# GpSimd makes the biased bits of six blocks instead of four, the first polynomial product moves into the slot of the masks, and all heads give VectorE 1664 columns

## The chip, the cores and the metric

The kernel runs on one core of one Trainium2 chip. The metric is the time of one execution in device microseconds (us). A core has TensorE (PE in the profile, with PEld for its weight loads), VectorE (DVE), ScalarE (ACT), GpSimd (POOL) and SyncE (SP, which issues DMAs). They run their own instruction streams and meet at semaphores.

## The reference

One transformer layer on x of 4 x 1024 x 128, 16 heads of 8 channels. Attention is done 16 times per head ("wavelengths" w), each with the scores scaled by cos(pm)^2, and the 16 results are added with weights; then a layer norm, a router over 8 experts plus the identity with the best two kept, the experts, and a second layer norm.

```python
def wl_step(acc, wl):
    cpm, iw = wl
    m = cpm[None, :, None, None]
    scores = jnp.einsum('bhqd,bhkd->bhqk', Q * m, K * m) * SCALE
    scores = scores * jnp.cos(KERR * scores * scores)
    attn = jax.nn.softmax(scores, axis=-1)
    out = jnp.einsum('bhqk,bhkd->bhqd', attn, V)
    return (acc + out * iw, None)
...
x = _layernorm(x + attention(x))
x = _layernorm(x + ffn(x))      # softmax router, top 2 of 9, 8 experts with gelu
```

## The kernel before, in words

There are 64 heads (4 batches x 16), done one after the other, and in each 16 **waves**, one per wavelength. The scores of a head lie in `scores` as 128 partitions x 8192 columns (8 key tiles of 1024 queries), two heads deep. For each wave the exponential of scale x score is needed, and then TensorE multiplies it with the values (line 825, with the head's sums in `pv`).

**ScalarE** makes the exponentials: one ACTIVATE per wave (line 700) into `ring`, which has two slots, even waves in slot 0, odd waves in slot 1. A wave w may start only when TensorE has finished wave w-2 (semaphore `slot_free`). In the eight odd waves ScalarE leaves out the last columns (1664 in the first 16 heads, 1536 in the other 48), and **VectorE** makes the exponentials of these by bit arithmetic; its share of one odd wave is a **block**, 0 to 7 in a head. A block is: the biased bits (one multiply-add to integer, line 980 on VectorE; for blocks 2, 3, 5 and 6 line 659 on GpSimd), the two masks that cut mantissa and exponent (983 and 984), and three products of a polynomial (989, 990, 992; called here the first, second and third). TensorE multiplies the block's two parts with `vlast`, the values times two constants (832 and 840). `vlast` is made per head by GpSimd with two small operations ("the scaling", line 644); TensorE waits for them (semaphore `vh_ready`) at wave 0 of the head, ahead of all its products:

```python
if w == 0:
    pe.wait_ge(vh_ready, n + 1)
pe.wait_ge(probs_ready, W * n + w + 1 + START)
```

GpSimd's stream is in order. In a head it made the four blocks of bits and then at once the scaling for the next head. A block's bits wait for the slot in `vprobs` (two slots, so TensorE must have finished the odd wave two blocks before, line 657) and for the third product of the block before (semaphore `vexp_step`).

VectorE's stream is written out by hand for each wave (`vector_head`). Masks of a block stand at an odd wave, the products at the next even one; blocks 0 and 1 of the next head have their masks at waves 13 and 15 and their products at waves 14 and 0. Between them stand the row maxima of the next head (952, waves 0 to 3), the copies of its scores (962, waves 6 to 9), the copies of the head's sums (1005) and their normalisation (1012 to 1017).

Heads 16 to 63 run in pairs, and each pair also does one **tile** of 128 rows of the feed-forward of an earlier batch. The pair's first head ("part 1") holds the projection, the norm and the router, and at waves 12 to 15 the hidden layer (882 on TensorE, copied by VectorE at 1050); the second head ("part 2") starts with four waves, then on ScalarE the router's exponential (730) and the gelu (732) with two table loads, and later the second expert product. After head 63 a tail does the last batch's feed-forward.

Of the kernel before, what the change touches and what calls it, by code (L numbers as in the profile page):

```python
# [20 lines left out]
I32 = mybir.dt.int32  # L21
# [6 lines left out]
P = 128  # L28
# [35 lines left out]
RSQRT_SEED = float(0x5F3759DF)  # L64

# [12 lines left out]
POOL_BLOCKS = (2, 3, 5, 6)  # L78
# [5 lines left out]
EARLY_COLS, LATE_COLS = 1664, 1536  # L84
# [12 lines left out]
def build(nc, x, wq, bq, wk, bk, wv, bv, wo, bo, pm, iw, rw, rb, w1, w2, out):  # L97
# [9 lines left out]
    with ctx:  # L107
# [55 lines left out]
        pool_scale = tile_small[:, 78:78 + 2 * POOL_WAVES].rearrange("p (a w) -> p a w", a=2)  # L163
# [336 lines left out]

        def route(then, views, four, nt):
# [145 lines left out]
        def head_bits(pool, n, buf, cols=LATE_COLS):  # L647
# [6 lines left out]
            for block in POOL_BLOCKS:  # L654
                pool.wait_ge(sc_free, USES * (n + 1))
                pool.wait_ge(slot_free, SLOTS + W * n + WAVES[block - VBUFS] + 1)
                pool.wait_ge(vexp_step, share(n, block))
                apart(pool)
                nc.gpsimd.tensor_scalar(vprobs[:, block % VBUFS, 0:cols].bitcast(I32),  # L659
                                        scores[:, buf, KT - VTILES:KT, :].rearrange("p k s -> p (k s)")[:, S * VTILES - cols:S * VTILES],  # L660
                                        pool_scale[:, buf, WAVES[block] - POOL_FIRST:WAVES[block] - POOL_FIRST + 1], BITS_AT_ZERO, ALU.mult, ALU.add).then_inc(pool_bits, 1)

        def pool_main(pool):
            pool.sem_inc(slot_free, SLOTS)
            all_stored(pool)
            scale_values(pool, 0, 0)
            head_bits(pool, 0, 0, cols=EARLY_COLS)
            scale_values(pool, 1, 1)
            head_bits(pool, 1, 1, cols=EARLY_COLS)
            scale_values(pool, 2, 0)  # L670
            with pool.Fori(1, FIRST_PAIR) as i:
                head_bits(pool, 2 * i, 0, cols=EARLY_COLS)
                scale_values(pool, 2 * i + 1, 1)
                head_bits(pool, 2 * i + 1, 1, cols=EARLY_COLS)
                scale_values(pool, 2 * i + 2, 0)

            def pair_bits(i, last=False):
                n = 2 * (i + FIRST_PAIR)
                head_bits(pool, n, 0)
                scale_values(pool, n + 1, 1)  # L680
                head_bits(pool, n + 1, 1)
                if not last:
                    scale_values(pool, n + 2, 0)
            last_tile = PAIRS - FIRST_PAIR - 1
            with pool.Fori(0, last_tile) as i:
                pair_bits(i)
            pair_bits(last_tile, True)

        def scalar_main(act):
# [35 lines left out]
            with act.Fori(0, PAIRS - FIRST_PAIR) as i:  # L725
# [4 lines left out]
                nc.scalar.activation(t_ex, t_lg, ACT.Exp).then_inc(tile_exp, 1)  # L730
# [233 lines left out]
        def exponents(dve, m, block, cols, first=False):  # L964
# [62 lines left out]
        def tile_part_one_vector(dve, i, step, then):  # L1027
# [109 lines left out]
        TILE_STEPS = 54  # L1137
# [524 lines left out]
```

## Time and profile before

| | before |
|---|---|
| median of 3 runs (lowest, highest) | 6813.72 us (6811.94, 6815.97) |
| the profiled execution: its time, its span | 6811.23 us, 6809.5 us |
| mean granted TensorE clock | 0.960 |
| ScalarE busy | 6640.2 us, 98% |
| VectorE busy | 6137.6 us, 90% |
| TensorE busy | 6034.4 us, 89% |
| GpSimd busy | 508.7 us, 7% |

A row of a timeline has the start in us, the length in us, engine, line, operation, output<-inputs, the shape and the count of merged instructions; in brackets stands the idle time of the engine before it and what ended it. The granted clock is 1.0 at 2.4 GHz and 0.5 at 1.2 GHz.

### The profile page before, as it was taken

What the parts mean: (1) busy time and instruction counts of PE and PEld (TensorE: products, weight loads), DVE (VectorE), ACT (ScalarE), POOL (GpSimd) and SP (SyncE); (2) the same over time, 40 slices, a digit from 0 to 9 for tenths busy, and PEclk for the clock granted to TensorE, in tenths of its full rate; (3) what the DMA queues carried; (4) which work ended last, traced back from release to release, by engine and by line L of the source; (5) the groups of instructions that cost most, each with busy time, mean ns of one, the idle gap of its engine ahead of it and who ended that gap; (6) DMA issues with size and microseconds to landing.
All of it is one profiled execution on the core that took longest, in us unless ns stands there. A gap on an engine that the chain in (4) does not pass through costs nothing.

```text
span 6809.5 us, 124518 instructions
## 1 busy us (share of the span) xinstructions
PE 6034.4 (89%) x48580; PEld 2327.2 (34%) x48580; DVE 6137.6 (90%) x6716; ACT 6640.2 (98%) x1209; POOL 508.7 (7%) x480
## 2 busy tenths in 40 slices
PE   8888888888989889899898898989899898989988
PEld 3333332332333333333333333333333333333336
DVE  8999999998999999999999999999999999999983
ACT  6999999999999999999999999999999999999993
POOL 0000100000000000000000000000000000000000
PEclk8999999999999999999999999999999999999999
DMA  2000000000101001001010010000010100100000
GB/s 62 5 3 5 5 3 5 5 3 7 31 23 31 22 26 31 20 26 31 22 29 23 23 31 21 26 27 24 26 32 20 30 23 23 31 21 26 27 20 36
DMA packets 127704, 150.90 MB, mean 22 GB/s; under 512 B 76704, under 2 KB 96032, under 8 KB 126880
## 3 DMA queue, kind: packets, MB, share of 16 engines
q1 hardware_dynamic: 122976, 140.57, 7.2%
q8 instruction: 437, 7.16, 0.4%
q10 hardware_dynamic: 4160, 2.10, 0.1%
q14 instruction: 131, 1.07, 0.1%
HBM read 132.14 MB, written 10.49 MB: 21 GB/s over the span
## 4 chain that ended last, share of the span: by engine, by line
ACT 49%; PE 28%; issue 14%; ACTq 5%; DVE 3%; DMA 0%; SPq 0%; DVEq 0%
ACT ring L700 48%; PE pv L825 19%; ACTq L697 4%; PE sc L882 2%; PE tr L850 2%; PE pv L840 2%; PE sc L752 1%; PE tr L1448 1%; PE sc L1438 1%; ACT tile_h L732 1%; DVE ring L990 1%; ACTq L698 1%; ACT L732 0%; PE sc L789 0%; DVE vprobs L989 0%
## 5 line engine op out<-in xcount | busy, mean ns | idle before, releaser
L700 ACT ACTIVATE ring<-scores 128x6656 f32<-128x6656 f32 (+2 forms) x1023 | 6425.6, 6372 | 18.9 <-PE pv L825 12.7
L825 PE MATMUL pv<-ring,vh 128*32 128x512 f32 x29696 | 3940.3, 626 | 697.4 <-ACT ring L700 693.1
L825 PEld LDWEIGHTS pv<-ring,vh 128*32 128x32 f32 x29696 | 1003.1, 114 | 3212.0 <-issue 2036.0
L832 PE MATMUL pv<-vpower,vlast 128*32 128x512 f32 (+1 forms) x3328 | 966.4, 569 | 0.0
L992 DVE SCALAR_TENSOR_TENSOR vprobs<-ring,vprobs 128x1536 f32<-128x1536 f32 (+1 forms) x512 | 917.3, 1792 | 17.6
L989 DVE SCALAR_TENSOR_TENSOR vprobs<-ring,vprobs 128x1536 f32<-128x1536 f32 (+1 forms) x512 | 914.5, 1786 | 19.7 <-issue 10.3
L990 DVE SCALAR_TENSOR_TENSOR ring<-ring 128x1536 f32<-128x1536 f32 (+1 forms) x512 | 913.4, 1784 | 0.0
L659 POOL TENSOR_SCALAR vprobs<-scores,tile_small 128x1536 int32<-128x1536 f32 (+1 forms) x256 | 403.5, 1576 | 6061.8 <-DVE vprobs L992 3256.4
L952 DVE TENSOR_REDUCE rowmax<-sc 128x1 f32<-128x1024 f32 x512 | 601.5, 1217 | 58.4 <-PE sc L752 55.9
L962 DVE COPY scores<-sc 128x1024 f32<-128x1024 f32 (+1 forms) x504 | 591.5, 1215 | 8.7 <-PE sc L789 8.7
L840 PE MATMUL pv<-vprobs,vlast 128*32 128x512 f32 (+1 forms) x3328 | 533.4, 567 | 0.0
L983 DVE TENSOR_SCALAR ring<-vprobs 128x1536 int32<-128x1536 int32 (+1 forms) x512 | 497.8, 972 | 20.8 <-POOL vprobs L659 9.9
L984 DVE TENSOR_SCALAR vpower<-vprobs 128x1536 int32<-128x1536 int32 (+1 forms) x512 | 495.9, 968 | 0.0
L850 PEld LDWEIGHTS tr<-fold,numer 128*128 128x128 f32 x3072 | 371.8, 191 | 324.2 <-issue 321.4
L850 PE MATMUL tr<-fold,numer 128*128 128x64 f32 x3072 | 424.5, 281 | 1.9 <-DVE numer L1005 1.9
L1005 DVE COPY numer<-pv 128x512 f32<-128x512 f32 x384 | 263.2, 685 | 121.6 <-PE pv L840 86.7
L752 PE MATMUL sc<-kt_,qt 8*128 8x512 f32 x2048 | 335.7, 641 | 26.3 <-DVE rowmax L952 26.2
L789 PE MATMUL sc<-qt,kt_ 9*128 9x512 f32 x2016 | 292.9, 640 | 2.3 <-DVE qt L956 2.3
L980 DVE TENSOR_SCALAR vprobs<-scores,scales_log 128x1536 int32<-128x1536 f32 (+2 forms) x256 | 263.4, 1029 | 7.8 <-DVE tile_z L1032 6.9
L832 PEld LDWEIGHTS pv<-vpower,vlast 128*32 128x32 f32 x3328 | 256.9, 110 | 37.0 <-issue 21.4
L1012 DVE RECIPROCAL recip<-tr 128x48 f32<-128x48 f32 (+1 forms) x192 | 80.7, 420 | 191.5 <-PE tr L850 191.5
L840 PEld LDWEIGHTS pv<-vprobs,vlast 128*32 128x32 f32 x3328 | 133.7, 110 | 305.8 <-issue 303.8
(186 smaller groups left out, 2757.4 us busy)
## 6 DMA issues: line engine op xcount, KB each, us to landing
tile_w<-in_L_ffn_w SPq DMA_DIRECT2D x192, 512.0 KB, 3.8
qt<-q_scratch SPq DMA_DIRECT2D x256, 36.0 KB
kt_<-k_scratch SPq DMA_DIRECT2D x256, 36.0 KB
ring<-in_L_ffn_w SPq DMA_DIRECT2D x2, 2048.0 KB, 11.4
ring<-in_L_attn_x ACTq DMA_DIRECT2D x4, 512.0 KB, 8.0
q_scratch<-ring SPq DMA_DIRECT2D x4, 512.0 KB, 5.1
k_scratch<-ring SPq DMA_DIRECT2D x4, 512.0 KB, 5.6
v_scratch<-ring SPq DMA_DIRECT2D x4, 512.0 KB, 5.4
```

The lines of the kernel that those rows point to most:

```text
L700: nc.scalar.activation(ring[:, i % SLOTS, 0:cols], scores[:, bass.ds(n % 2, 1), :, :].rearrange("p o k s -> p (o k s)")[:, 0:cols], ACT.Ex ...
L825: last = nc.tensor.matmul(sums(g, begin, min(end, edge)), vh[:, buf, kt, window], ring[:, w % SLOTS, begin:min(end, edge)], start=(first a ...
L832: nc.tensor.matmul(sums(g, begin, end), vlast[:, buf, kt - KT + VTILES, 0, window], vpower[:, at, begin - edge:end - edge], start=False, s ...
L840: last = nc.tensor.matmul(sums(2 * qh + kt % 2, begin, end), vlast[:, buf, kt - KT + VTILES, 1, window], vprobs[:, at, begin - edge:end - ...
L850: last = nc.tensor.matmul(tr[:, 0, at * 2 * VC:(at + 1) * 2 * VC], numer[:, blk * P:(blk + 1) * P], fold[:, :], start=True, stop=True)
L952: nc.vector.tensor_reduce(rowmax[:, t:t + 1], sc[:, t % 2, :], axis=AX.X, op=ALU.max).then_inc(sc_free, 1)
L962: nc.vector.tensor_copy(scores[:, bass.ds(m % 2, 1), k, :].rearrange("p o s -> p (o s)"), sc[:, use % 2, :]).then_inc(sc_free, 1)
L983: nc.vector.tensor_scalar(mant.bitcast(I32), bits, MANTISSA, ONE, ALU.bitwise_and, ALU.bitwise_or).then_inc(vexp_step, 1)
L984: nc.vector.tensor_scalar(vpower[:, at, 0:cols].bitcast(I32), bits, EXPONENT, None, ALU.bitwise_and).then_inc(vexp_step, 1)
L989: nc.vector.scalar_tensor_tensor(probs, mant, EXP2_GAMMA, probs, ALU.add, ALU.mult).then_inc(vexp_step, 1)
L990: nc.vector.scalar_tensor_tensor(mant, mant, EXP2_ALPHA, mant, ALU.add, ALU.mult).then_inc(vexp_step, 1)
L992: nc.vector.scalar_tensor_tensor(probs, mant, EXP2_BETA, probs, ALU.add, ALU.mult).then_inc(vexp_step, 1)
```

## The change

Five things: GpSimd makes the bits of blocks 0 and 1 too, for the next head; the first product of a block follows the masks directly; ScalarE leaves out 1664 columns in all heads; the norm and the routing of a tile are written with nine fewer steps; and GpSimd's stream is put in another order, by head: the scaling of the head, the copy of the next head's scale factors, blocks 2, 3, 5, 6, and then blocks 0 and 1 of the next head.

```diff
-POOL_BLOCKS = (2, 3, 5, 6)
+POOL_BLOCKS = (0, 1, 2, 3, 5, 6)
...
-EARLY_COLS, LATE_COLS = 1664, 1536
+EARLY_COLS, LATE_COLS = 1664, 1664
...
+        def block_bits(pool, n, buf, block, cols):
+            pool.wait_ge(sc_free, USES * (n + 1))
+            if not (isinstance(n, int) and n == 0 and block < VBUFS):
+                read = W * n + WAVES[block - VBUFS] if block >= VBUFS else W * (n - 1) + WAVES[block - VBUFS]
+                pool.wait_ge(slot_free, SLOTS + read + 1)
+            if not (isinstance(n, int) and n == 0 and block == 0):
                 pool.wait_ge(vexp_step, share(n, block))
...
+        def pool_head(pool, n, buf, cols=LATE_COLS, ahead=None, more=True):
+            scale_values(pool, n, buf)
+            if more:
+                head_scales(pool, n + 1, 1 - buf)
+            for block in POOL_BLOCKS[VBUFS:]:
+                block_bits(pool, n, buf, block, cols)
+            for block in POOL_BLOCKS[:VBUFS]:
+                if more:
+                    block_bits(pool, n + 1, 1 - buf, block, cols if ahead is None else ahead)
...
+            head_scales(pool, 0, 0)
+            for block in POOL_BLOCKS[:VBUFS]:
+                block_bits(pool, 0, 0, block, EARLY_COLS)
+            pool_head(pool, 0, 0, EARLY_COLS)
...
             nc.vector.tensor_scalar(vpower[:, at, 0:cols].bitcast(I32), bits, EXPONENT, None, ALU.bitwise_and).then_inc(vexp_step, 1)
+            probs = vprobs[:, at, 0:cols]
+            dve.wait_ge(vexp_step, base + STEPS_OF[block] - 3)
+            nc.vector.scalar_tensor_tensor(probs, mant, EXP2_GAMMA, probs, ALU.add, ALU.mult).then_inc(vexp_step, 1)
 
         def polynomials(dve, m, block, cols):
             base, probs, mant = share(m, block), vprobs[:, block % VBUFS, 0:cols], ring[:, 1, KT * S - cols:KT * S]
-            dve.wait_ge(vexp_step, base + STEPS_OF[block] - 3)
-            nc.vector.scalar_tensor_tensor(probs, mant, EXP2_GAMMA, probs, ALU.add, ALU.mult).then_inc(vexp_step, 1)
+            dve.wait_ge(vexp_step, base + STEPS_OF[block] - 2)
...
-                layer_norm(then, tile_z[:, :], tile_x1[:, :], 1, t_norm, dve).then_inc(tile_x1_made, 1)
+                tile_norm(then, tile_z[:, :], tile_x1[:, :], dve).then_inc(tile_x1_made, 1)
...
-        TILE_STEPS = 54
+        TILE_STEPS = 45
```

GpSimd, the last pair of heads (62 and 63), before: the copy of the scale factors (`tile_small<-scales_log`), the bits (`vprobs<-scores`) of blocks 2, 3, 5, 6, and the scaling for head 63 (`vlast<-vh`).

```order
L651 COPY tile_small<-scales_log 128x9 [waits pool_bits]
L659 TENSOR_SCALAR vprobs<-scores,tile_small 128x1536 [waits vexp_step,slot_free,pool_scaled,sc_free]
L659 TENSOR_SCALAR vprobs<-scores,tile_small 128x1536 [waits vexp_step,sc_free,slot_free] x3
L644 TENSOR_SCALAR vlast<-vh 128x2x8 [waits v_loaded]
L644 TENSOR_SCALAR vlast<-vh 128x2x8
L651 COPY tile_small<-scales_log 128x9 [waits pool_bits]
```

The same place of the changed kernel:

```order
L677 TENSOR_SCALAR vlast<-vh 128x2x8 [waits v_loaded]
L677 TENSOR_SCALAR vlast<-vh 128x2x8
L684 COPY pool_scale<-scales_log 128x13 [waits pool_bits]
L697 TENSOR_SCALAR vprobs<-scores,pool_scale 128x1664 [waits pool_scaled,vexp_step,sc_free,slot_free]
L697 TENSOR_SCALAR vprobs<-scores,pool_scale 128x1664 [waits vexp_step,sc_free,slot_free] x5
L677 TENSOR_SCALAR vlast<-vh 128x2x8 [waits v_loaded]
L677 TENSOR_SCALAR vlast<-vh 128x2x8
```

The scaling for head 63 has moved from behind block 6 of head 62 to behind block 1 of head 63, which is the last of the five merged rows of bits.

VectorE, waves 14 to 15 of a part 2, before: the third product of the next head's block 0, the copy of the head's sums, then bits and masks of the next head's block 1.

```order
L992 SCALAR_TENSOR_TENSOR vprobs<-ring,vprobs 128x1536 [waits vexp_step]
L1003 REGISTER_ALU
L1004 REGISTER_ALU [waits slot_free]
L1005 COPY numer<-pv 128x512 [waits tr_full]
L980 ISA [waits sc_free,slot_free]
L980 TENSOR_SCALAR vprobs<-scores,scales_log 128x1536
L982 REGISTER_ALU
L983 TENSOR_SCALAR ring<-vprobs 128x1536 [waits vexp_step]
L984 TENSOR_SCALAR vpower<-vprobs 128x1536
```

The same place of the changed kernel:

```order
L1038 SCALAR_TENSOR_TENSOR vprobs<-ring,vprobs 128x1664 [waits vexp_step]
L1049 REGISTER_ALU
L1051 COPY numer<-pv 128x512 [waits tr_full,slot_free]
L1016 REGISTER_ALU
L1027 TENSOR_SCALAR ring<-vprobs 128x1664 [waits pool_bits]
L1028 TENSOR_SCALAR vpower<-vprobs 128x1664
L1030 REGISTER_ALU
L1031 SCALAR_TENSOR_TENSOR vprobs<-ring,vprobs 128x1664 [waits vexp_step]
```

The masks of block 1 now wait for GpSimd (`pool_bits`) where VectorE's own operation stood, and the first product (line 1031) stands behind them.

## Rows read from the trace of the kernel before

**Rows 1.** The page's first part: busy us, share of the span, instructions.
```profile
PE 6034.4 (89%) x48580; PEld 2327.2 (34%) x48580; DVE 6137.6 (90%) x6716; ACT 6640.2 (98%) x1209; POOL 508.7 (7%) x480
```
**Rows 2.** Groups by shape: count, busy us, mean ns, idle before, what ended it.
```profile
L700 ACT ACTIVATE ring<-scores 128x8192 f32<-128x8192 f32 x391 | 2747.5, 7027 | 13.7 <-PE pv L825 12.7
L700 ACT ACTIVATE ring<-scores 128x6656 f32<-128x6656 f32 x384 | 2206.2, 5745 | 4.5 <-PE pv L840 4.1
L700 ACT ACTIVATE ring<-scores 128x6528 f32 x120 | 676.5, 5637 | 0.0
L989 DVE SCALAR_TENSOR_TENSOR vprobs<-ring,vprobs 128x1536 f32<-128x1536 f32 x384 | 672.9, 1752 | 17.6 <-issue 10.3
L983 DVE TENSOR_SCALAR ring<-vprobs 128x1536 int32<-128x1536 int32 x384 | 366.9, 956 | 18.6 <-POOL vprobs L659 9.9 <-issue 2.1
L989 DVE SCALAR_TENSOR_TENSOR vprobs<-ring,vprobs 128x1664 f32<-128x1664 f32 x128 | 241.6, 1887 | 2.2
L980 DVE TENSOR_SCALAR vprobs<-scores,scales_log 128x1536 int32<-128x1536 f32 x192 | 194.5, 1013 | 7.5 <-DVE tile_z L1032 6.9
L983 DVE TENSOR_SCALAR ring<-vprobs 128x1664 int32<-128x1664 int32 x128 | 130.9, 1022 | 2.2
```
**Rows 3.** Windows: us, busy of PE, PEld, DVE, ACT, POOL (instructions), PEclk, DMA share, GB/s.
```profile
3039.59:3247.27 207.68, 188.77 (x1534) 71.99 (x1530) 192.20 (x220) 207.57 (x37) 15.06 (x14) 0.97 0.09 26
...
3128.70:3132.00 3.30, 3.30 (x16) 0.88 (x20) 2.92 (x12) 3.30 (x1) 0.00 (x0) 0.50 0.00 0
...
3230.00:3233.60 3.60, 3.60 (x34) 0.95 (x33) 3.57 (x5) 3.60 (x1) 0.00 (x0) 1.00 0.63 154
```
**Rows 4.** GpSimd's timeline at four places.
```profile
57.01 0.58 POOL L644 TENSOR_SCALAR vlast<-vh 128x16 f32<-128x16 f32 x2 [48.85 <-DMA vh<-v_scratch]
...
1038.84 2.27 POOL L644 TENSOR_SCALAR vlast<-vh 128x16 f32<-128x16 f32 x2
...
1083.33 1.66 POOL L659 TENSOR_SCALAR vprobs<-scores,tile_small 128x1664 int32<-128x1664 f32 x1 [42.21 <-PE pv L840]
...
6629.81 1.55 POOL L659 TENSOR_SCALAR vprobs<-scores,tile_small 128x1536 int32<-128x1536 f32 x1 [11.43 <-PE pv L840]
```
**Rows 5.** VectorE's timeline at four places.
```profile
70.63 1.89 DVE L992 SCALAR_TENSOR_TENSOR vprobs<-ring,vprobs 128x1664 f32<-128x1664 f32 x1
...
1039.11 1.02 DVE L983 TENSOR_SCALAR ring<-vprobs 128x1664 int32<-128x1664 int32 x1
1040.04 1.02 DVE L984 TENSOR_SCALAR vpower<-vprobs 128x1664 int32<-128x1664 int32 x1
...
3223.72 1.23 DVE L1050 COPY tile_h<-sc 128x1024 f32<-128x1024 f32 x1 [1.71 <-PE sc L882]
...
6631.47 0.96 DVE L983 TENSOR_SCALAR ring<-vprobs 128x1536 int32<-128x1536 int32 x1 [4.16 <-POOL vprobs L659]
```
**Rows 6.** TensorE's timeline: last products of a head, first ones of the next.
```profile
64.77 6.33 PE L825 MATMUL pv<-ring,vh 128*32 128x512 f32 x32 [3.63 <-ACT ring L716]
...
1072.85 3.64 PE L825 MATMUL pv<-ring,vh 128*32 128x512 f32 x32 [1.86 <-ACT ring L700]
...
1081.98 1.06 PE L840 MATMUL pv<-vprobs,vlast 128*32 128x128 f32 x8
...
3053.11 5.50 PE L825 MATMUL pv<-ring,vh 128*32 128x512 f32 x32 [3.82 <-ACT ring L700]
...
3128.70 5.26 PE L825 MATMUL pv<-ring,vh 128*32 128x512 f32 x32 [2.43 <-ACT ring L700]
...
3227.07 1.03 PE L840 MATMUL pv<-vprobs,vlast 128*32 128x512 f32 x6
...
3230.02 3.64 PE L825 MATMUL pv<-ring,vh 128*32 128x512 f32 x32
```
**Rows 7.** ScalarE's timeline, at the start and in a late pair.
```profile
91.85 37.50 ACT L700 ACTIVATE ring<-scores 128x8192 f32<-128x8192 f32 x6 [8.04 <-PE pv L825]
...
3247.27 0.20 ACT L730 ACTIVATE tile_small<-tile_small 128x9 f32<-128x9 f32 x1
```

More of the change, by code:

```diff
@@ L64 @@
 RSQRT_SEED = float(0x5F3759DF)
+HALF_SEED = RSQRT_SEED - 2.0 ** 30 - 2.0 ** 22
 LOG2E = float(np.log2(np.e))
@@ L499, in layer_norm, with tile_norm, tile_route, pick @@
             return last
+        def tile_norm(then, src, dst, dve):
+            stats, mv, half_, y_, t_ = t_norm
+            then(nc.vector.bn_stats(stats[:, 0, :], src))
+            apart(dve)
+            then(nc.vector.bn_aggr(mv[:, 0, :], stats[:, 0, :]))
+            then(nc.vector.tensor_scalar(half_, mv[:, :, 1], EPS, -0.5, ALU.add, ALU.mult))
+            then(nc.vector.tensor_scalar(y_.bitcast(I32), half_.bitcast(I32), -0.5, HALF_SEED, ALU.mult, ALU.add))
+            for _ in range(3):
+                then(nc.vector.scalar_tensor_tensor(t_, y_, y_, half_, ALU.mult, ALU.mult))
+                then(nc.vector.scalar_tensor_tensor(y_, t_, 1.5, y_, ALU.add, ALU.mult))
+            return nc.vector.tensor_scalar(dst, src, mv[:, 0, 0:1], y_, ALU.subtract, ALU.mult)
+        def tile_route(then):
+            lg, ex, pr, eq, oh, oh2, gates = (a[:, 0, :] for a in t_route)
+            m4, s4, r4 = t_four
+            def pick(dst, src):
+                then(nc.vector.tensor_reduce(m4, src, axis=AX.X, op=ALU.max))
+                then(nc.vector.scalar_tensor_tensor(eq, src, m4, rank[:, :], ALU.is_equal, ALU.mult))
+                then(nc.vector.tensor_reduce(m4, eq, axis=AX.X, op=ALU.max))
+                then(nc.vector.tensor_scalar(dst, eq, m4, None, ALU.is_equal))
+            then(nc.vector.tensor_reduce(s4, ex, axis=AX.X, op=ALU.add))
+            then(nc.vector.reciprocal(r4, s4))
+            then(nc.vector.tensor_scalar(pr, ex, r4, None, ALU.mult))
+            pick(oh, pr)
+            then(nc.vector.scalar_tensor_tensor(lg, oh, -2.0, pr, ALU.mult, ALU.add))
+            pick(oh2, lg)
+            then(nc.vector.tensor_tensor(oh, oh, oh2, ALU.add))
+            then(nc.vector.tensor_tensor(gates, oh, pr, ALU.mult))
         def route(then, views, four, nt):
@@ L665, in pool_main @@
             all_stored(pool)
[L666 to L683, printed above, removed]
+            head_scales(pool, 0, 0)
+            for block in POOL_BLOCKS[:VBUFS]:
+                block_bits(pool, 0, 0, block, EARLY_COLS)
+            pool_head(pool, 0, 0, EARLY_COLS)
+            pool_head(pool, 1, 1, EARLY_COLS)
+            with pool.Fori(1, FIRST_PAIR - 1) as i:
+                pool_head(pool, 2 * i, 0, EARLY_COLS)
+                pool_head(pool, 2 * i + 1, 1, EARLY_COLS)
+            pool_head(pool, H - 2, 0, EARLY_COLS)
+            pool_head(pool, H - 1, 1, EARLY_COLS, LATE_COLS)
             last_tile = PAIRS - FIRST_PAIR - 1
             with pool.Fori(0, last_tile) as i:
-                pair_bits(i)
-            pair_bits(last_tile, True)
+                n = 2 * (i + FIRST_PAIR)
+                pool_head(pool, n, 0)
+                pool_head(pool, n + 1, 1)
+            pool_head(pool, NH - 2, 0)
+            pool_head(pool, NH - 1, 1, more=False)
         def scalar_main(act):
@@ L1042, in tile_part_one_vector @@
                 then(nc.vector.tensor_tensor(t_lg, tr[:, 1, 3 * P:3 * P + NR].rearrange("p (t r) -> p t r", r=NR), over_tiles(rb_sb, 1), ALU.add))
-                then(nc.vector.tensor_reduce(t_four[0], t_lg, axis=AX.X, op=ALU.max))
-                nc.vector.tensor_tensor(t_lg, t_lg, wide(t_four[0], 1), ALU.subtract).then_inc(tile_logits_made, 1)
+                nc.vector.tensor_reduce(t_four[0], t_lg, axis=AX.X, op=ALU.max, negate=True).then_inc(tile_logits_made, 1)
         def copy_hidden(dve, i, k):
@@ L1053, in tile_gates @@
             dve.wait_ge(tile_exp, i + 1)
-            route(then, t_route, t_four, 1)
+            tile_route(then)
             then(nc.vector.scalar_tensor_tensor(tile_z[:, :], tile_x1[:, :], t_route[6][:, 0, NE:NE + 1], tile_x1[:, :], ALU.mult, ALU.add))
@@ L1070, in tile_finish @@
             dve.wait_ge(tile_stored, 16 * i + START)
-            layer_norm(then, tile_z[:, :], tile_out[:, :], 1, t_norm, dve).then_inc(tile_done, 1)
+            tile_norm(then, tile_z[:, :], tile_out[:, :], dve).then_inc(tile_done, 1)
         def vector_head(dve, n, i=None, part=0, then=None, more=True, carried=True, cols=LATE_COLS, ahead=None):
```

18 lines of the change are left out of this document (8 added, 10 removed).

## The prediction

> **What bounds the kernel now.** I read the page's busy times first: ScalarE works through 98% of the span, VectorE 90%, TensorE 89%, GpSimd 7% [rows 1]. Then the groups by shape: ScalarE's waves of 6656 columns are 384 of 5.745 us, with 4.5 us of idle time ahead of all of them together, and those of 8192 columns have 13.7 us, most of it at the start [rows 2]. One late pair of heads says the same: ScalarE is busy 207.57 of 207.68 us [rows 3]. So every microsecond taken from ScalarE counts in full, as long as no other engine comes late; and every wait put on ScalarE counts in full too. Behind it VectorE has 192.20 us and TensorE 188.77 in the same window, so their reserve is 15 to 19 us in a pair, spread over many places. Where it is thinnest is at the change of heads, which I read on TensorE's timeline [rows 6].
>
> **What the change takes off ScalarE.** In 48 heads the eight odd waves fall from 6656 to 6528 columns: 5.745 to 5.637 us [rows 2], 384 x 0.108 = 41.5 us. This is the whole direct gain; the first 16 heads have these columns already.
>
> **What it does to VectorE.** A block of 1664 instead of 1536 columns costs 0.135 us more in each of three products and 0.066 in each of two masks [rows 2], 0.54 in all, 8.6 us for the 16 blocks of a late pair. The bits of blocks 0 and 1 go, 4 x 1.013 = 4.05 us [rows 2]. The net is 4.5 us a pair; the nine small steps of a tile that go make it less, and I leave them out. The first product in the slot of the masks is moved, not added. All of this is hidden as long as VectorE's reserve of 15.5 us in a pair holds; the price if it doesn't is a rival below. TensorE's products with 128 more columns run beside others in its four column groups: the odd wave's last row is 1.03 us long at 1536 columns and 1.06 at 1664 [rows 6], 0.03 x 384 = 12 us, all beside ScalarE's waves; I count nothing, since TensorE waits for ScalarE elsewhere in every head [rows 6].
>
> **What it adds: a wait at each change of heads.** GpSimd's stream is in order, and the scaling of a head's values now stands behind the bits of that head's block 1. These bits wait for the slot that TensorE reads in wave 15 of the head before. And TensorE waits for the scaling ahead of wave 0. Before, the scaling was made some five waves earlier (1038.84, where the next head begins on TensorE at 1072.85 [rows 4, 6]), and nobody waited for it. Now there is a chain TensorE, GpSimd, TensorE at 63 changes of heads. I price it from E, the end of the last product of a head.
>
> GpSimd's start: a last product that begins at 1081.98 and takes 1.06 ends at 1083.04, and bits that waited for it start at 1083.33 [rows 4, 6], so 0.29. The bits of 1664 columns take 1.66 [rows 4]: done at E + 1.95. VectorE, which waits for them, starts its masks 0.11 later (6629.81 + 1.55 to 6631.47) [rows 4, 5]. The scaling starts in the same moment. Alone its two operations take 0.58 [rows 4]; where VectorE's masks began 0.27 us into it they took 2.27 and ended at 1041.11, with the second mask (1040.04 + 1.02 = 1041.06) [rows 4, 5]. So GpSimd stands still while the two masks run. Here the masks begin 0.11 us after the bits, so I take the row of 2.27: with 0.1 for the signal TensorE starts wave 0 at about E + 4.1; the bounds are E + 2.6 (0.58) and E + 4.4.
>
> The length of wave 0's product is 3.64 us after a wait of 1.86, but 5.26 after one of 2.43 and 5.50 after one of 3.82 [rows 6]. The granted clock says why: 0.50 (1.2 GHz) in the first 3.3 us of the wave at 3128.70, 1.00 (2.4 GHz) through the one at 3230.02, which no wait preceded [rows 3]. A wait of 4 us lies beyond all three, so I take 5.3: wave 0 ends at E + 9.4; bounds E + 6.3 (3.64) and E + 9.9. ScalarE's wave 2 needs that end, since it writes the same slot.
>
> - **The first 16 changes** (heads 0 to 16). TensorE sits idle for 1.86 us from E to 1072.85, where wave 0's exponentials are there [rows 6]; wave 1 takes 5.64 [rows 2]; so ScalarE wants wave 2 at E + 7.5 and waits 1.9. Bounds 0 and 2.4. Times 16: 30 us (0 to 38).
> - **Part 2 to part 1** (23 changes). Here the idle time from E to wave 0 is 2.43 [rows 6]; wave 2 is wanted at E + 8.05 and waits 1.4; bounds 0 and 1.9. Times 23: 32 us (0 to 44).
> - **Part 1 to part 2** (24 changes). E is 3227.07 + 1.03 = 3228.10, but the hidden layer follows and wave 0 began at 3230.02 [rows 6]. GpSimd's bits wait here for VectorE: the copy of a hidden slice begins at 3223.72 [rows 5], two products of 1.89 follow it, so block 0 is done at about 3228.7 and the bits at 3230.5. VectorE then copies the last hidden slice, so the scaling runs alone (0.58) and TensorE starts at 3231.2, 1.2 late. ScalarE's wave 2 is followed back from the router's exponential, which follows wave 3 at 3247.27 [rows 7]: less 5.75 and 7.03 [rows 2], less the 0.2 that two shorter odd waves save, wave 2 is wanted at 3234.3. Wave 0 ends at 3234.85 at the higher level and at 3236.5 at the lower: a wait of 0.5 or 2.2; up to 3 if VectorE comes later and the masks meet the scaling here too. I take 1.3, nearer to the higher level, as the wait is short. Times 24: 31 us (7 to 72).
> - **The start.** The first scaling now stands behind block 1 of head 0, whose bits wait for block 0's last product at 72.5 [rows 5]. With 0.7 for the slower bits of block 0, 1.9 for those of block 1 and 2.2 for the scaling, TensorE's first wave starts at 77.3 instead of 64.77 [rows 6], 12.5 later; but ScalarE's wait of 8.04 a little later [rows 7], which is for the row maxima behind block 1, is then covered. 4 us (0 to 12.5).
>
> Sum: -41.5 + 30 + 32 + 31 + 4 = +55.5. On the profiled execution's 6811.2 that is 6866.7; the median of the runs lies 2.5 above that execution, so 6869 us.
>
> **Rivals.**
> 1. *The wait stays hidden and the gain shows: 6788.* One mechanism: wave 0 runs at the higher level after its wait. Then it takes 3.64, and from E + 3.86 or sooner it ends before ScalarE wants it in the first two kinds of change; part 1 to part 2 costs 0.5 x 24 = 12, the start 4: -41.5 + 16 = -25.5. For it: the row with a wait of 1.86 and 3.64. Against it: 2.43 and 3.82, both slow [rows 6].
> 2. *VectorE becomes the bound: 6922.* If its idle 15.5 us of a pair are all waits that stay, a pair lasts 192.2 + 4.5 + 15.5 = 212.2 instead of 207.7: 24 x 4.5 = +108. For it: VectorE is 93% busy in the pair [rows 3]. Against it: its idle time is mostly spent waiting for TensorE, and shrinks when VectorE is late.
> 3. *The scaling waits for the first product too: 6943.* The second scaling operation misses the gap behind the masks and stands still through the product of 1.89 us that now follows them at once: 1.9 x 39 changes = +74 on the forecast. Against it: at 1038.84 it ended with the masks although the first product followed there also. The Trainium skill, "SBUF — State Buffer", section "Who interferes with whom", has a rule for this: a VectorE operation with two inputs in SBUF shuts out a GpSimd operation that reads SBUF, and whichever starts first holds the ports to its end. By that rule the masks' part agrees with rows 4 and 5, and the product would hold GpSimd off as well if it got in first.
> 4. *The change doesn't take the columns off ScalarE's path: 6910.* The shorter odd waves give nothing back because TensorE's end of part 1 sets the pace there; the forecast without its gain. Against it: only 4.1 us of ScalarE's idle time are put down to the odd waves' last product [rows 2].
>
> **How the numbers follow.** Chances: forecast 0.72, rival 1 0.12, rival 2 0.07, rival 3 0.05, rival 4 0.04. The time is the forecast's, 6869. The range, 6800 to 6925, lets the waits fall to about a quarter of their sum or grow by half; it leaves out rivals 1 and 3 and holds rivals 2 and 4. The forecast's own range is 6830 to 6915. A measurement of this kernel can tell about 0.2% from no change, 13.6 us. Faster by more than that needs rival 1 or waits at their lower bounds: 0.11. Within it: the sums at a half: 0.08. Slower: 0.81.
>
> **What would show it.** Right: the scaling's two operations start behind the bits of block 1 at each change of heads and end with VectorE's masks; TensorE's wave 0 has 3 to 4.5 us of idle time ahead of it, ended by GpSimd, and is 5 us long or more; ScalarE has a wait of 1 to 2.5 us ahead of wave 2, some 63 times, for the product of wave 0; its odd waves are all 5.64; GpSimd's bits are 384. Wrong: no wait on ScalarE at wave 2 (rival 1), waits on ScalarE in the middle of heads that go back to VectorE's third product or row maxima (rival 2), scaling that ends with the first product (rival 3). The forecast is off most easily in the level at which wave 0 runs, 1.7 us at each change.

## The result and the profile after

The changed kernel takes **7022.93 us** (median of 4 runs, 7019.39 to 7023.98) against 6813.98 for the kernel before beside it: a ratio of 1.0307, 95% interval [1.0295, 1.0320]. The forecast of 6869 and its range up to 6925 were too low. The span of the profiled execution grew from 6809.5 to 7020.8 us.

The page's first part, which answers [rows 1]: ScalarE is busy 27.8 us less, and 211 us more pass.

```profile
PE 6099.3 (87%) x50116; PEld 2480.3 (35%) x50116; DVE 6239.6 (89%) x6372; ACT 6612.4 (94%) x1209; POOL 845.8 (12%) x608
```

The groups by shape, as in [rows 2] (count, busy us, mean ns, idle before, what ended it). ScalarE's waves are now line 744, TensorE's product with the ring 869, the third part's product 884.

```profile
L744 ACT ACTIVATE ring<-scores 128x8192 f32<-128x8192 f32 x391 | 2747.9, 7028 | 162.3 <-PE pv L869 160.0
L744 ACT ACTIVATE ring<-scores 128x6528 f32<-128x6528 f32 x392 | 2210.1, 5638 | 9.8 <-PE pv L884 9.8
...
L744 ACT ACTIVATE ring<-scores 128x8192 f32 x120 | 843.0, 7025 | 54.3 <-PE pv L869 52.9
L744 ACT ACTIVATE ring<-scores 128x6528 f32 x120 | 676.4, 5637 | 31.5 <-PE pv L884 31.5
```

The odd waves have fallen to 5.638 us as forecast. In their place stand 258 us of idle time ahead of ScalarE's waves, nearly all for TensorE. The list of waits (us in total, times, longest) says what TensorE waited for: 64 times for GpSimd's scaling (line 677), and 15 times for the row of maxima that VectorE makes (`qt`, line 1000), which the forecast does not have.

```profile
PE pv L869 <- POOL vlast L677: 235.7, 64, 16.3
...
ACT ring L744 <- PE pv L869: 212.9, 77, 14.0
...
ACT ring L744 <- PE pv L884: 41.3, 44, 2.1
...
PE sc L833 <- DVE qt L1000: 36.9, 15, 2.5
```

Three places of the timelines follow: an early change of heads (281 to 292), wave 9 of an early head (323 to 339), and two successive changes from part 1 to part 2 (3145 and 3361). GpSimd's rows, which answer [rows 4]: bits (697), scaling (677), copy of the scale factors (684).

```profile
281.71 1.66 POOL L697 TENSOR_SCALAR vprobs<-scores,pool_scale 128x1664 int32<-128x1664 f32 x1 [11.57 <-PE pv L884]
283.45 2.12 POOL L677 TENSOR_SCALAR vlast<-vh 128x16 f32<-128x16 f32 x2
285.52 1.93 POOL L684 COPY pool_scale<-scales_log 128x13 f32 x1
...
3146.07 1.66 POOL L697 TENSOR_SCALAR vprobs<-scores,pool_scale 128x1664 int32<-128x1664 f32 x1 [9.03 <-DVE vprobs L1038]
3147.81 2.12 POOL L677 TENSOR_SCALAR vlast<-vh 128x16 f32<-128x16 f32 x2
...
3361.50 1.66 POOL L697 TENSOR_SCALAR vprobs<-scores,pool_scale 128x1664 int32<-128x1664 f32 x1 [9.33 <-DVE vprobs L1038]
3363.24 0.58 POOL L677 TENSOR_SCALAR vlast<-vh 128x16 f32<-128x16 f32 x2
```

VectorE's rows ([rows 5]): masks (1027, 1028), first product (1031), row of maxima (1000), third product (1038), copy of a hidden slice (1095).

```profile
283.47 1.06 DVE L1027 TENSOR_SCALAR ring<-vprobs 128x1664 int32<-128x1664 int32 x1 [1.19 <-POOL vprobs L697]
284.44 1.01 DVE L1028 TENSOR_SCALAR vpower<-vprobs 128x1664 int32<-128x1664 int32 x1
285.49 1.89 DVE L1031 SCALAR_TENSOR_TENSOR vprobs<-ring,vprobs 128x1664 f32<-128x1664 f32 x1
...
328.38 1.89 DVE L1031 SCALAR_TENSOR_TENSOR vprobs<-ring,vprobs 128x1664 f32<-128x1664 f32 x1
330.19 1.28 DVE L1000 SCALAR_TENSOR_TENSOR qt<-sc,row_sign,qt 128x1024 f32<-128x1024 f32 x1
...
3144.01 1.89 DVE L1038 SCALAR_TENSOR_TENSOR vprobs<-ring,vprobs 128x1664 f32<-128x1664 f32 x1
...
3146.42 1.22 DVE L1095 COPY tile_h<-sc 128x1024 f32<-128x1024 f32 x1
3147.83 1.06 DVE L1027 TENSOR_SCALAR ring<-vprobs 128x1664 int32<-128x1664 int32 x1 [0.20 <-POOL vprobs L697]
...
3359.44 1.89 DVE L1038 SCALAR_TENSOR_TENSOR vprobs<-ring,vprobs 128x1664 f32<-128x1664 f32 x1
...
3362.82 1.23 DVE L1095 COPY tile_h<-sc 128x1024 f32<-128x1024 f32 x1 [0.88 <-PE sc L926]
3363.96 1.02 DVE L1027 TENSOR_SCALAR ring<-vprobs 128x1664 int32<-128x1664 int32 x1
```

TensorE's rows ([rows 6]): last product of a head, wave 0 of the next, and at 331 the scores of the next head, which stand ahead of a wave.

```profile
280.47 1.05 PE L884 MATMUL pv<-vprobs,vlast 128*32 128x512 f32 x6
285.71 6.50 PE L869 MATMUL pv<-ring,vh 128*32 128x512 f32 x32 [4.19 <-POOL vlast L677]
...
331.52 1.19 PE L833 MATMUL sc<-qt,kt_ 9*128 9x512 f32 x8 [2.48 <-DVE qt L1000]
...
3150.06 6.22 PE L869 MATMUL pv<-ring,vh 128*32 128x512 f32 x32 [3.73 <-POOL vlast L677]
...
3363.95 3.64 PE L869 MATMUL pv<-ring,vh 128*32 128x512 f32 x32 [1.17 <-POOL vlast L677]
```

ScalarE's rows ([rows 7]) end the chain at each place.

```profile
292.35 7.03 ACT L744 ACTIVATE ring<-scores 128x8192 f32 x1 [3.51 <-PE pv L869]
...
338.89 5.65 ACT L744 ACTIVATE ring<-scores 128x6528 f32 x1 [2.11 <-PE pv L884]
...
3156.42 7.03 ACT L744 ACTIVATE ring<-scores 128x8192 f32<-128x8192 f32 x1 [6.14 <-PE pv L869]
...
3367.72 7.03 ACT L744 ACTIVATE ring<-scores 128x8192 f32<-128x8192 f32 x1 [1.14 <-PE pv L869]
```

The chain of the early change is the forecast one: E is 281.52, bits to 283.37, scaling to 285.57, held until both masks are done (285.45), TensorE at E + 4.19. But wave 0 then takes 6.50 us. A window over it, as in [rows 3], shows the level of 1.2 GHz almost to its end (PEclk 0.55):

```profile
285.71:292.20 6.49, 6.49 (x33) 1.48 (x33) 5.46 (x3) 3.13 (x1) 1.74 (x1) 0.55 0.00 0
```

ScalarE's waits by place, summed from its rows. "Forecast" is the prediction's term.

| ScalarE waits at | times | forecast us | measured us |
|---|---|---|---|
| wave 2, the first 16 changes | 16 | 30 | 56.6 |
| wave 2, part 2 to part 1 | 23 | 32 | 64.2 |
| wave 2, part 1 to part 2 | 24 | 31 | 75.6 |
| start of the kernel, more than before | 1 | 4 | 4.9 |
| waves 7 and 9 of early heads | 16 | 0 | 33.3 |
| other places, more than before | | 0 | 4.6 |

That is 239.2 us of waits more than before; less the 27.8 that ScalarE is busy less, it is the 211 us by which the span grew.

### The profile page after: what moved, and what is told of

Same layout as the page of the kernel before. It is cut to its first block, busy times and chain, and to the rows that moved or that the text cites. A ratio compares the mean times of both kernels' runs of the same rounds, so it can differ in the third digit from the quotient of the medians.

```text
span 7020.8 us, 127820 instructions
## 1 busy us (share of the span) xinstructions
PE 6099.3 (87%) x50116; PEld 2480.3 (35%) x50116; DVE 6239.6 (89%) x6372; ACT 6612.4 (94%) x1209; POOL 845.8 (12%) x608
## 4 chain that ended last, share of the span: by engine, by line
ACT 33%; PE 31%; DVE 15%; issue 14%; POOL 3%; ACTq 3%; DVEq 1%; POOLq 0%; DMA 0%; SPq 0%
ACT ring L744 31%; PE pv L869 21%; DVE ring L1036 3%; ACTq L741 2%; DVE rowmax L996 2%; PE sc L796 2%; POOL vprobs L697 2%; PE pv L884 2%; PE tr L894 2%; DVE vpower L1028 2%; POOL vlast L677 2%; DVE scores L1006 1%; DVE vprobs L1031 1%; PE sc L926 1%; ACT tile_h L776 1%
## 5 line engine op out<-in xcount | busy, mean ns | idle before, releaser
L744 ACT ACTIVATE ring<-scores 128x6528 f32<-128x6528 f32 (+1 forms) x1023 | 6395.6, 6332 | 257.9 <-PE pv L869 212.9
L869 PE MATMUL pv<-ring,vh 128*32 128x512 f32 (+1 forms) x29696 | 3994.1, 630 | 752.5 <-ACT ring L744 513.4
L869 PEld LDWEIGHTS pv<-ring,vh 128*32 128x32 f32 x29696 | 1061.5, 115 | 3070.9 <-issue 2057.8
L697 POOL TENSOR_SCALAR vprobs<-scores,pool_scale 128x1664 int32<-128x1664 f32 x384 | 636.1, 1657 | 5937.4 <-DVE vprobs L1038 4473.9
L1036 DVE SCALAR_TENSOR_TENSOR ring<-ring 128x1664 f32<-128x1664 f32 x512 | 965.6, 1886 | 39.6 <-issue 30.2
L1031 DVE SCALAR_TENSOR_TENSOR vprobs<-ring,vprobs 128x1664 f32<-128x1664 f32 x512 | 968.9, 1892 | 18.2 <-DVE vpower L1028 0.7
L1038 DVE SCALAR_TENSOR_TENSOR vprobs<-ring,vprobs 128x1664 f32<-128x1664 f32 x512 | 968.8, 1892 | 17.6
L1027 DVE TENSOR_SCALAR ring<-vprobs 128x1664 int32<-128x1664 int32 x512 | 524.3, 1024 | 92.1 <-POOL vprobs L697 87.6
L1028 DVE TENSOR_SCALAR vpower<-vprobs 128x1664 int32<-128x1664 int32 x512 | 521.5, 1019 | 0.0
L876 PEld LDWEIGHTS pv<-vpower,vlast 128*32 128x32 f32 x4096 | 311.3, 109 | 147.8 <-issue 86.6
L938 PEld LDWEIGHTS sc<-tile_w,tile_h 128*128 128x128 f32 x1536 | 178.8, 192 | 60.4 <-issue 41.1
L938 PE MATMUL sc<-tile_w,tile_h 128*128 128x128 f32 x1536 | 195.8, 281 | 0.0
```

The costliest lines, as they stand in the source:

```text
L744: nc.scalar.activation(ring[:, i % SLOTS, 0:cols], scores[:, bass.ds(n % 2, 1), :, :].rearrange("p o k s -> p (o k s)")[:, 0:cols], ACT.Ex ...
L869: last = nc.tensor.matmul(sums(g, begin, min(end, edge)), vh[:, buf, kt, window], ring[:, w % SLOTS, begin:min(end, edge)], start=(first a ...
L876: nc.tensor.matmul(sums(g, begin, end), vlast[:, buf, kt - KT + VTILES, 0, window], vpower[:, at, begin - edge:end - edge], start=False, s ...
L1036: nc.vector.scalar_tensor_tensor(mant, mant, EXP2_ALPHA, mant, ALU.add, ALU.mult).then_inc(vexp_step, 1)
L1038: nc.vector.scalar_tensor_tensor(probs, mant, EXP2_BETA, probs, ALU.add, ALU.mult).then_inc(vexp_step, 1)
```

## The experiments

Twelve kernels ran. Diffs are against the changed kernel where nothing else is said.

**Scaling early.** The scaling of head n+1 goes back ahead of its blocks 0 and 1.

```diff
         def pool_head(...):
-            scale_values(pool, n, buf)
             if more:
                 head_scales(pool, n + 1, 1 - buf)
             for block in POOL_BLOCKS[VBUFS:]:
                 block_bits(pool, n, buf, block, cols)
+            if more:
+                scale_values(pool, n + 1, 1 - buf)
...
+            scale_values(pool, 0, 0)
             head_scales(pool, 0, 0)
```

> The changed kernel, but the scaling of the next head's values stands behind block 6 and ahead of the next head's blocks 0 and 1, as it did before the change. Theory (the scaling behind block 1 is what costs): TensorE no longer waits for GpSimd ahead of wave 0, so ScalarE's waits at wave 2 of the head (56.6 + 64.2 + 75.6 = 196 us in the changed kernel's trace) and some 5 us at the start go, and the 31.5 us at wave 9 of the early heads stay: 7023 - 201 = 6822 us, between 6810 and 6840. Rival (VectorE, 89% busy, is the new bound and the wait for GpSimd only covers it): the waits move to VectorE's late blocks and the time stays above 6900.

Measured 6906.14, ratio 1.0134 [1.0117, 1.0151]. The waits at wave 2 are gone, all but the start's 1 us, so the moved scaling made them. But only 117 of the 201 us came back: in 22 pairs ScalarE now waits 3.9 us at wave 4, 86.2 us together. The early waits at wave 9, which the theory left at 31.5 us, fell to 18.8 (5 times). The wait for GpSimd had covered a second one: the theory held for the waits, the rival for the time.

**Row first.** In heads without a tile VectorE makes the row ahead of the masks and the first product.

```diff
-                    elif at == 5 and part:
+                    elif at == 5:
                         set_row(dve, n + 1)
...
-                if more and at == 5 and not part:
-                    set_row(dve, n + 1)
```

> The changed kernel, but in heads without a tile VectorE makes the row of maxima of the next head at wave 5 ahead of that wave's masks and first product, as heads with a tile have it already. Theory (the first product, 1.89 us, now stands ahead of the row in these heads): the waits of 2.1 us at wave 9 of 15 early heads and the one of 1.77 go, 33 us: 6990 us. Rival (the wait at wave 9 is a late effect of the wait at wave 2 of the same head): nothing changes, 7023.

Measured 6978.56, ratio 1.0240 [1.0223, 1.0257]: 44 us less, where the theory had 33. The waits at wave 9 are gone, and the early ones at wave 2 fell from 3.5 to 2.5, all but the last (5.2), as wave 0 takes some 6.0 us instead of 6.5.

**Both edits.**

> The changed kernel with both edits: the scaling ahead of the next head's blocks 0 and 1, and the row of maxima ahead of wave 5's masks. If the two waits are independent and are all that the change costs: 7023 - 201 - 33 = 6789 us (6775 to 6810), which is the kernel before less some 25 us. If VectorE or TensorE's added columns bind: 6815 or more, with ScalarE's waits spread over the heads.

Measured 6883.25, ratio 1.0104 [1.0087, 1.0121], 94 us above the 6789 of independent waits. The 22 waits at wave 4 stay, 86.6 us. Where they come from is seen on VectorE at a change from part 2 to part 1 (E is 3360.40): the norm's last step, VectorE's loop jump, the last two products of block 1, the row maxima of the next head (998).

```profile
3368.72 0.34 DVE L512 TENSOR_SCALAR tile_out<-tile_z,tile_small 128x128 f32<-128x128 f32 x1
3370.39 1.89 DVE L1038 SCALAR_TENSOR_TENSOR ring<-ring 128x1664 f32<-128x1664 f32 x1 [1.32 <-issue]
3372.32 1.89 DVE L1040 SCALAR_TENSOR_TENSOR vprobs<-ring,vprobs 128x1664 f32<-128x1664 f32 x1
3374.13 1.22 DVE L998 TENSOR_REDUCE rowmax<-sc 128x1 f32<-128x1024 f32 x1
```

On TensorE the scores for the next maxima (`sc<-kt_,qt`) wait 0.69 us for VectorE, and wave 2 behind them runs nearly all at the lower level (granted clock 0.56 over its 6.43 us); ScalarE waits 3.86 at wave 4.

```profile
3375.40 2.81 PE L798 MATMUL sc<-kt_,qt 8*128 8x512 f32 x8 [0.69 <-DVE rowmax L998]
3378.14 6.43 PE L871 MATMUL pv<-ring,vh 128*32 128x512 f32 x32
```

In the kernel before VectorE's rows at the same jump show a gap of 0.46:

```profile
3132.77 0.35 DVE L498 TENSOR_SCALAR tile_out<-tile_z,tile_small 128x128 f32<-128x128 f32 x1
3133.58 1.76 DVE L989 SCALAR_TENSOR_TENSOR vprobs<-ring,vprobs 128x1536 f32<-128x1536 f32 x1 [0.46 <-issue]
```

**Clock held.** Nine unused products stand on TensorE ahead of its wait for the scaling; the output is not touched.

```diff
             for at in range(W):
+                if at == 0 and tile_no is None and carried:
+                    for _ in range(9):
+                        nc.tensor.matmul(tr[:, 1, 0:W * H], ident[:, :], scales[:, :], start=True, stop=True)
                 weigh_values(pe, n, buf, at, cols)
```

> The changed kernel with nine unused products added on TensorE (128x128 by 256 columns, into columns of a bank that holds nothing at that time; the result is not touched) ahead of wave 0's wait for the scaling, in heads without a tile. Theory (half of the cost at a change of heads is that TensorE, after a wait of 4 us, runs all of wave 0 at the lower clock level): TensorE still starts wave 0 at E + 4.2, but wave 0 takes 3.6 to 4.5 instead of 6.5 us, and ScalarE's 16 early waits at wave 2 fall from 3.6 to about 1 each: 7023 - 42 = 6981 us. Rival (the wait alone sets ScalarE's wait, and the length of wave 0 comes from something else, such as VectorE or the weights beside it): wave 0 stays above 6 us and the time at 7023.

Measured 6973.94, ratio 1.0237 [1.0220, 1.0254]. GpSimd's chain is as long as it was (E is 279.38, wave 0 starts 4.18 later), but wave 0 takes 3.64 and its window shows the clock at 1.00. The 16 early waits fell from 56.6 to 4.7 us, 1.77 of these at head 16, which has a tile and no unused products. The other two kinds of change were not edited and still have 63.9 and 80.4 us. TensorE's rows (the last of the unused products, wave 0) and the window:

```profile
280.71 2.75 PE L950 MATMUL tr<-scales,ident 128*128 128x256 f32 x12
283.56 3.64 PE L869 MATMUL pv<-ring,vh 128*32 128x512 f32 x32
```

```profile
283.56:287.20 3.64, 3.64 (x33) 1.04 (x33) 3.57 (x3) 3.64 (x1) 1.74 (x1) 1.00 0.00 0
```

**Columns alone**: the kernel before, with `LATE_COLS = 1664`.

> The kernel before with one edit: ScalarE leaves out 1664 columns in all heads. Theory A (VectorE's and TensorE's reserve takes the added columns): the odd waves' 41.5 us come off, 6812 - 41 = 6771 us, without new waits on ScalarE. Theory B (at a change from part 2 to part 1 the row maxima of the next head, which began 12.46 us after the last product of the head before, now begin some 1.2 later, about where they begin in the version with both edits, 13.7): ScalarE gets waits of up to 3.9 us at wave 4 of the pairs, 85 us in all, and the time is 6800 to 6860.

Measured 6915.05, ratio 1.0147 [1.0132, 1.0163]: worse than theory B. ScalarE waits 4.9 us at wave 4 of 23 pairs (113 us) and 21 us at wave 11. VectorE's rows at one change (E is 3153.75): the copy of the sums starts 1.75 after E, 0.37 in the kernel before (median), and the row maxima 14.41 after E instead of 12.45.

```profile
3155.50 0.68 DVE L1005 COPY numer<-pv 128x512 f32<-128x512 f32 x1
...
3168.16 3.67 DVE L952 TENSOR_REDUCE rowmax<-sc 128x1 f32<-128x1024 f32 x3
```

**Maxima first**: with both edits, and in a part 1 the first two row maxima ahead of block 1's last products.

```diff
-                if at == 0:
+                if at == 0 and part != 1:
                     blocks_of(dve, n, at, cols, more, ahead)
...
-                if at:
+                if at or part == 1:
                     blocks_of(dve, n, at, cols, more, ahead)
```

> The changed kernel with both edits (scaling early, row first) and a third: at wave 0 of a part 1 VectorE makes the first two row maxima ahead of the last two products of block 1. Theory (what is left of the loss are 22 waits of 3.9 us at wave 4, because the row maxima come after these products): the waits go, 6883 - 88 = 6795 us (6785 to 6805), faster than the kernel before by 0.25%. Rival (VectorE's load as a whole binds): the waits move to another wave and the time stays above 6850.

Measured 6815.14, ratio 1.0002 [0.9993, 1.0011]. The waits at wave 4 are gone, which confirms their cause; 23 new ones of 1.7 us came at wave 7, for a block's last product. So the time is 20 us above the theory's 6795: the rival was right that waits move, but not in its time.

**Product back**: with both edits, and the three lines of the first product back at the head of `polynomials`.

> The changed kernel with both edits, and the first product back in the slot of the other two, so that it stands behind VectorE's loop jump as in the kernel before. The gap that VectorE shows at the jump, 0.47 us in the kernel before and 1.32 in the changed one, 22 times, is what makes the row maxima late. Theory A (the gap is long because the first product was moved ahead of the jump): it goes back to 0.47, the row maxima begin 0.85 earlier, most of the 22 waits at wave 4 go: 6797 to 6820 us. Theory B (the gap belongs to the shorter norm or the length of the loop): it stays 1.3 and the time 6883.

Measured 6803.71, ratio 0.9986 [0.9976, 0.9995]: the time of theory A. The gap at the jump is even shorter than before, 0.19.

**Long norm**: with both edits and the old `layer_norm` in the two places.

> The changed kernel with both edits, and the old, longer norms of a tile (13 small steps and the scaling instead of 10). Theory B of the gap (the shorter norm at the end of the loop leaves VectorE less time to reach the jump): the gap at the jump falls from 1.32 to about 0.5 while the norm takes 0.3 more, the row maxima come 0.5 earlier and part or all of the 22 waits at wave 4 go: 6797 to 6850 us. Theory A (the moved product): the gap stays 1.3, the maxima come 0.3 later: 6885 to 6895 us.

Measured 6814.70, ratio 1.0003 [0.9994, 1.0012], as theory B had it: the gap is 0.47, and 31 us of waits are left at wave 4. Undoing either half, the moved product or the shorter norm, shortens the gap, so neither alone is its cause.

**Longer loop**: with both edits, and twelve small writes that only lengthen VectorE's code.

```diff
+        unused = sb("unused", [P, 12])
...
+                if at == 9 and part == 2:
+                    for k in range(12):
+                        nc.vector.memset(unused[:, k:k + 1], 0.0)
```

> The changed kernel with both edits (6883 us) and twelve writes of one unused column at wave 9 of a part 2 on VectorE, which only make the code of its loop longer; the result is not touched. The gap at the loop's jump was 0.19, 0.47, 0.47 and 1.32 us in four versions, and neither the moved product nor the shorter norm alone gives the long one. Theory (it depends on how the code of the loop lies, not on its work): with the loop about as long as in the version with the long norm the gap falls to about 0.5, the row maxima begin at about 12.9 instead of 13.7, and the 22 waits at wave 4 shrink from 3.9 to below 1.5: 6800 to 6840 us. Rival (the gap comes from the sequence of work at the jump, a moved product followed by a short norm): it stays 1.3, and the time 6883 to 6890.

Measured 6799.44, ratio 0.9980 [0.9971, 0.9989]: 84 us less, as the theory had it, and the fastest of all. The order of work at the jump is that of the version with both edits; the gap is 0.86 shorter (E is 3332.11, so the maxima begin 12.73 after it):

```profile
3340.30 0.35 DVE L513 TENSOR_SCALAR tile_out<-tile_z,tile_small 128x128 f32<-128x128 f32 x1
3341.11 1.89 DVE L1039 SCALAR_TENSOR_TENSOR ring<-ring 128x1664 f32<-128x1664 f32 x1 [0.46 <-issue]
3343.03 1.89 DVE L1041 SCALAR_TENSOR_TENSOR vprobs<-ring,vprobs 128x1664 f32<-128x1664 f32 x1
3344.84 2.35 DVE L999 TENSOR_REDUCE rowmax<-sc 128x1 f32<-128x1024 f32 x2
```

What the late maxima cost is seen on TensorE's wave 2, here and in the version with both edits:

```profile
3348.30 3.64 PE L872 MATMUL pv<-ring,vh 128*32 128x512 f32 x32
```

It starts 16.19 us after E here and 17.74 there, 1.55 later, but ends 4.34 later, since there it takes 6.43 us instead of 3.64 (granted clock 0.56 instead of 1.00). So by these rows 2.79 us of ScalarE's wait of 3.86 are the lower level; no run held the clock here.

The Trainium skill, "Runtime: NRT & Kernel Launch", section "Instruction fetch mechanics", says that an engine's code comes in blocks and that a taken jump to code outside of those at hand waits for a fetch. A gap that changes with twelve instructions more would fit that; no run here shows the fetch itself.

**Own bits**: the version with the product back, and `POOL_BLOCKS = (2, 3, 5, 6)`.

> The changed kernel with both edits and the first product back (6804 us), and with the bits of blocks 0 and 1 back on VectorE, so that GpSimd makes four blocks as before. Theory A (GpSimd's bits are what makes room for 1664 columns: at a change from part 2 to part 1 VectorE would copy the head's sums 1 to 2 us after the last product, as with the columns alone, where it was 2.06 and the row maxima began at 14.7): the maxima begin 14 us or later, ScalarE waits 3 to 5 us at wave 4 of 23 pairs, and the time is 6880 to 6920. Theory B (the shorter norm and routing made the room): the time stays at 6800 to 6825.

Measured 6891.62, ratio 1.0114 [1.0098, 1.0129]: inside theory A's range. The copy of the sums starts at E + 1.56 instead of 0.32, as theory A has it; but the gap grew too, from 0.19 to 1.14, so the two causes are mixed in this time. "Columns alone", whose gap is 0.46, shows the missing room by itself (the copy at E + 2.06, median).

**1600 columns**: the version with the product back, with `LATE_COLS = 1600`.

> The changed kernel with both edits and the first product back, with 1600 columns left out in the late heads instead of 1664. ScalarE's odd waves cost 20.7 us more than at 1664. Theory (at 1664 there are still some 22 us of small waits for VectorE's blocks, which 64 columns less take away): 6785 to 6800 us. Rival (these waits stay): 6804 + 21 = 6825 us.

Measured 6813.39, ratio 1.0001 [0.9992, 1.0010]: between the two. ScalarE's waits fell only from 40 to 32 us, 11 of these at the start.

**The change with 1536 columns.**

> The changed kernel as it was given, but with 1536 columns in the late heads, as before the change. Theory (the moved scaling costs by itself, and the columns have no part in it): the odd waves cost 41 us more, the waits at wave 2 lose about 0.25 each, as bits and masks are shorter: 7023 + 41 - 15 = 7049 us. Rival (VectorE, loaded by the columns, has doubled the waits): the waits of 6.1 us at every second change from part 1 to part 2 fall to 1.1 and those from part 2 to part 1 to 1.4 as predicted, some 90 us: 6975 us or less.

Measured 6963.22, ratio 1.0220 [1.0205, 1.0236]: the rival. Without the columns the 75.6 us at wave 2 of a part 2 are all gone, and those from part 2 to part 1 are 48.7 instead of 64.2, where the rival had 32; the early ones stay (54.0 at wave 2, 33.2 at wave 9). The moved scaling costs by itself; VectorE's load added 91 us in these two kinds of wait.

The versions that have no wait for the scaling ("maxima first", with its other order, left out) line up by one number. From their rows, as medians over the 23 changes from part 2 to part 1: the gap at VectorE's jump, the start of the first row maximum after E, and ScalarE's waits at wave 4.

| version | gap us | maxima at E + | waits at wave 4, us |
|---|---|---|---|
| before | 0.47 | 12.45 | 0 |
| 1600 columns | 0.19 | 12.01 | 0 |
| product back | 0.19 | 12.62 | 0 |
| longer loop | 0.47 | 12.73 | 0 |
| long norm | 0.47 | 13.33 | 31 (22) |
| both edits | 1.32 | 13.74 | 87 (22) |
| scaling early | 1.32 | 13.73 | 86 (22) |
| own bits | 1.14 | 14.65 | 106 (23) |
| columns alone | 0.46 | 14.72 | 113 (23) |

Up to 12.73 nothing happens; 0.6 later the waits are there. The two pairs of versions whose loops differ only in their columns (before and columns alone, 1600 columns and product back) have the same gap within a pair, 0.47 and 0.46, 0.19 and 0.19, though their timing differs. The last pair stands outside of VectorE's loop, has no jump, and has no wait with both edits (12.32), while the 22 changes with a jump all have one.

## Why the prediction was wrong

The kind and place of the new wait were right; the sizes of the terms were not, and four steps failed: the length of wave 0, the scaling that "runs alone", the first product that is only moved, and VectorE's reserve.

- **ScalarE's gain** was right on the rows: 384 x (5.745 - 5.638) = 41 us. Busy time fell by only 27.8. Most of the difference is overlap: a wave that follows another at once begins 0.1 us before that one's end, a wave that waits does not, and these overlaps fell from 92.5 us (932 waves) to 81.7 (839).
- **The new wait** at 63 changes of heads was right in kind and place, and from part 2 to part 1 and in the early heads in its start too: E + 4.3 (median; 4.19 in the rows) against E + 4.1, with the scaling held through both masks (2.12 us). "Scaling early" takes the waits at wave 2 away.
- **The length of wave 0** was mis-sized: 5.3 us assumed, 6.1 to 6.6 measured in these two kinds of change, after 4.1 to 4.3 us without work. The row of 6.33 after 3.63 stood in [rows 6]; the forecast took the ones of 5.26 and 5.50, before which TensorE had been idle 2.43 and 3.82. "Clock held" shows that the level was the price: 52 of the 56.6 us at the early changes, where the forecast had 30. From part 2 to part 1, where wave 0 is as slow but no run held the clock, 64.2 came for 32. Nor can the length be read from the wait alone, as the forecast did. In the kernel before, two early changes with the same wait have different lengths (the first two rows below); with 1536 columns, 7 of the 23 changes from part 2 to part 1 are like the third row. What decides between them is open.

```profile
373.54 5.34 PE L825 MATMUL pv<-ring,vh 128*32 128x512 f32 x32 [2.40 <-ACT ring L700]
...
473.46 3.64 PE L825 MATMUL pv<-ring,vh 128*32 128x512 f32 x32 [2.40 <-ACT ring L700]
```

```profile
2399.02 4.93 PE L869 MATMUL pv<-ring,vh 128*32 128x512 f32 x32 [4.03 <-POOL vlast L677]
```

- **Part 1 to part 2** failed on "VectorE then copies the last hidden slice, so the scaling runs alone". It does at 14 of the 24 changes (3363.24, 0.58 us; ScalarE waits 1.14, near the forecast's 1.3). At the other 10 the third product, which the bits wait for, ends 1.55 us after E instead of 0.54. So the copy of the slice (3146.42) is over before the bits are, the masks begin 0.02 us after the scaling, wave 0 runs at the lower level too, and ScalarE waits 6.1 (4.7 once). The bound for this, "3 if the masks meet the scaling here too", was half of it: 75.6 us came for 31. With 1536 columns these waits are gone: the added columns make VectorE late.
- **"All of this is hidden as long as VectorE's reserve of 15.5 us in a pair holds"** was the step that failed by itself. The pair's reserve says nothing of the place: at the change of heads VectorE had 0.3 to 0.9 us to spare (12.73 against 12.45, none left at 13.33). Alone the columns cost 102 us instead of gaining 41. In the changed kernel this lay under the wait for the scaling, and showed when that was gone. The waits go back to VectorE's row maxima, which is rival 2's sign, and cost 86 us with both edits where the rival had 108; but VectorE doesn't run short of busy time, as that rival's sum has it. With both edits the 0.85 us of a loop jump decide it, and they weigh so much because TensorE's wave 2 falls to the lower level.
- **The moved first product** was counted as moved and free. In early heads it stands ahead of the row of maxima (328.38, then 330.19), so TensorE waits 2.48, and ScalarE 33.3 us in all, for which the forecast had nothing; "row first" gives back 44.
- **Rival 3** didn't come: the scaling ended with the masks, which read one tensor each. The rule of the Trainium skill, "SBUF — State Buffer", section "Who interferes with whom", is seen one step later: the copy of the scale factors that started beside the first product took 1.93 us, to that product's end, instead of 0.20 alone. The trace agrees there, but nobody waits for this copy.

From 7022.93, the scaling and the row give 140 us, the code of the loop 84: that is 6799, near rival 1's 6788, but not by its mechanism, and 0.2% faster than before. What is left open is why the jump costs 0.19, 0.47 or 1.3 us: that twelve added instructions change it is shown, which position is good is not.

## What to carry to other kernels

An engine's reserve counts at the place where its work is waited for: measure from the event that starts the chain (here E) to the row that others wait for, and ask what half a microsecond more does there. When one wait is taken away, look for the one that it covered before adding up gains. A moved small operation inherits everything that it now stands behind, and TensorE's first wave after a wait is to be priced at both clock levels: after some 4 us it took 4.9 to 6.6 us at nearly all changes here, and 3.64 at the higher level.

## What the runs showed of the hardware

VectorE's gap at a loop jump was from 0.19 to 1.32 us, by the version of the loop's code, and twelve unused writes of one column took it from 1.32 to 0.47 and saved 84 us. Two GpSimd operations on 128x16 took 0.58 us alone and 2.12 beside two masks of VectorE, though they had started 0.02 us ahead of the first. TensorE's wave of 32 products took 3.64 us after unused products and 6.50 after as long a wait without them; after the same wait of 2.40 it took 3.64 at one change and 5.34 at another.
